# An FFN in strict sequence with full-width down steps, and attention projections issued one chunk ahead

## The edit

The FFN runs one token tile after the other, with single buffers for the transposed activations and the product; the gate and up results have two SBUF buffers, chosen by the weight slab, where they had three in rotation. The down projection takes all four subtiles in one pass of 32 steps with eight matmuls each over eight PSUM banks. In attention the projections of chunk ch + 1 are issued ahead of the recurrence of chunk ch, in two sets of SBUF buffers; a projection's matmul waits for the eviction of its own PSUM bank (two earlier), where it waited for the latest eviction.

```diff
...
-            xqT = [fb(f"xqT{i}", [P, NCT, TTILE], BF16) for i in range(2)]
-            gate_w = [fb(f"gate_w{i}", [P, IW]) for i in range(3)]
-            u_w = [fb(f"u_w{i}", [P, IW]) for i in range(3)]
-            hbuf = [fb(f"hbuf{i}", [P, NSUB, II], F16) for i in range(2)]
+            xqT = fb("xqT", [P, NCT, TTILE], BF16)
+            gate_w = [fb(f"gate_w{i}", [P, IW]) for i in range(2)]
+            u_w = [fb(f"u_w{i}", [P, IW]) for i in range(2)]
+            hbuf = fb("hbuf", [P, NSUB, II], F16)
...
-            hqT = [fb(f"hqT{i}", [P, 2 * P], BF16) for i in range(2)]
...
-            NPAIR = max(1, NSUB // 2)
-            SPP = min(2, NSUB)
-            st = {"gu_te": {}, "rounds_v": {}, "hq_toks": {}, "xqT_toks": {},
-                  "dn_evac": 0, "bank_evac": {}, "buf_free": {}}
-
-            def quant(tt):
+            hqT = [fb(f"hqT{i}", [P, TTILE], BF16) for i in range(2)]
+            for tt in range(NTT):
...
-                if state["xqT_te"].get(alt):
-                    nc.sync.wait_ge(TE.sem, state["xqT_te"][alt])
-                qso.wait(nc.sync, tok)
...
+                nc.sync.wait_ge(TE.sem, state["xqT_te"]) if state["xqT_te"] else None
+                for t_ in xq_toks:
+                    qso.wait(nc.sync, t_)
+                xqT_toks = []
                 for ct in range(NCT):
-                    toks.append(qtr.put(ap2(xqT[alt], ct * TTILE, TTILE),
-                                        sxq[:, ct * P:(ct + 1) * P],
-                                        transpose=True))
-                state["xq_war"][alt] = toks[-1]
-                st["xqT_toks"][tt] = toks
-
-            def gu(tt):
-                alt = tt % 2
-                for t_ in st["xqT_toks"][tt]:
+                    xqT_toks.append(qtr.put(ap2(xqT, ct * TTILE, TTILE),
+                                            sxq[:, ct * P:(ct + 1) * P],
+                                            transpose=True))
+                state["xq_war"][alt] = xqT_toks[-1]
+                for t_ in xqT_toks:
                     qtr.wait(TE, t_)
-                G.wait(V, st["rounds_v"].get(tt - 2, 0))
-                bank_evac = st["bank_evac"]
-                buf_free = st["buf_free"]
                 tern_war = {}
-                gcnt = [0]
+                bank_evac = {}
+                buf_free = {}
+                G.wait(V)
+                TE.wait(V)
...
-                        if (gcnt[0] % 3) in buf_free:
-                            S.wait(G, buf_free[gcnt[0] % 3])
-                        gb = gcnt[0] % 3
-                        gcnt[0] += 1
-                        S.inc(nc.scalar.activation(gate_w[gb][:], psum(bk_g, IW),
-                                                   ACT.Silu,
-                                                   scale=gsc2[alt][:, sub:sub + 1]))
-                        S.inc(nc.scalar.activation(u_w[gb][:], psum(bk_u, IW),
-                                                   ACT.Copy,
-                                                   scale=usc2[alt][:, sub:sub + 1]))
+                        if sb_ in buf_free:
+                            S.wait(G, buf_free[sb_])
+                        S.inc(nc.scalar.activation(gate_w[sb_][:], psum(bk_g, IW),
+                                                   ACT.Silu, scale=gsc[:, sub:sub + 1]))
+                        S.inc(nc.scalar.activation(u_w[sb_][:], psum(bk_u, IW),
+                                                   ACT.Copy, scale=usc[:, sub:sub + 1]))
                         bank_evac[bk_g] = S.c - 1
                         bank_evac[bk_u] = S.c
                         G.wait(S)
-                        G.inc(nc.gpsimd.tensor_mul(
-                            ap2(hbuf[alt], sub * II + iw * IW, IW),
-                            gate_w[gb][:], u_w[gb][:]))
-                        buf_free[gb] = G.c
+                        G.inc(nc.gpsimd.tensor_mul(ap2(hbuf, sub * II + iw * IW, IW),
+                                                   gate_w[sb_][:], u_w[sb_][:]))
+                        buf_free[sb_] = G.c
...
-            def rounds(tt):
...
-            def down(tt):
-                alt = tt % 2
-                shq = scr_hq[alt]
+                for t_ in hq_toks:
+                    qso.wait(nc.sync, t_)
+                dn_war = {}
                 last_hqT = None
-                dn_war = {}
-                for p_ in range(NPAIR):
-                    for t_ in st["hq_toks"][tt][p_ * SPP:(p_ + 1) * SPP]:
-                        qso.wait(nc.sync, t_)
-                    if st["dn_evac"]:
-                        TE.wait(V, st["dn_evac"])
-                    for ic in range(NIT):
-                        hb = ic % 2
-                        guard = dn_war.get((p_, ic - 2), dn_war.get((p_ - 1, NIT - 2 + ic)))
-                        if guard:
-                            nc.sync.wait_ge(TE.sem, guard)
-                        thq = qtr.put(ap2(hqT[hb], 0, SPP * P),
-                                      shq[p_ * SPP * P:(p_ + 1) * SPP * P,
-                                          ic * P:(ic + 1) * P],
-                                      transpose=True)
-                        tds = qtern.put(dslab[hb][:], scr_dT[ic * P:(ic + 1) * P, :])
-                        qtr.wait(TE, thq)
-                        qtern.wait(TE, tds)
-                        for su in range(SPP):
-                            for cw in range(NCW):
-                                inst = nc.tensor.matmul(
-                                    psum(4 + su * NCW + cw, CW),
-                                    ap2(hqT[hb], su * P, P),
-                                    ap2(dslab[hb], cw * CW, CW),
-                                    start=(ic == 0), stop=(ic == NIT - 1))
-                        TE.inc(inst)
-                        dn_war[(p_, ic)] = TE.c
-                        last_hqT = thq
-                    V.wait(TE)
-                    for su in range(SPP):
-                        sub = p_ * SPP + su
-                        ti = tt * NSUB + sub
-                        V.inc(nc.vector.scalar_tensor_tensor(
-                            ap2(xres, ti * C, C), psum(4 + su * NCW, C),
-                            dsc2[alt][:, sub:sub + 1], ap2(xres, ti * C, C),
-                            ALU.mult, ALU.add))
-                    V.wait(V)
-                    st["dn_evac"] = V.c
+                for ic in range(NIT):
+                    hb = ic % 2
+                    if ic >= 2:
+                        nc.sync.wait_ge(TE.sem, dn_war[ic - 2])
+                    thq = qtr.put(hqT[hb][:], shq[:, ic * P:(ic + 1) * P],
+                                  transpose=True)
+                    tds = qtern.put(dslab[hb][:], scr_dT[ic * P:(ic + 1) * P, :])
+                    qtr.wait(TE, thq)
+                    qtern.wait(TE, tds)
+                    if ic == 0:
+                        TE.wait(V)
+                        TE.wait(S)
+                        TE.wait(G)
+                    for sub in range(NSUB):
+                        for cw in range(NCW):
+                            inst = nc.tensor.matmul(
+                                psum(sub * NCW + cw, CW),
+                                ap2(hqT[hb], sub * P, P),
+                                ap2(dslab[hb], cw * CW, CW),
+                                start=(ic == 0), stop=(ic == NIT - 1))
+                    TE.inc(inst)
+                    dn_war[ic] = TE.c
+                    last_hqT = thq
                 state["hq_war"][alt] = last_hqT
-
-            quant(0)
-            for t in range(NTT):
-                gu(t)
-                if t >= 1:
-                    down(t - 1)
-                if t + 1 < NTT:
-                    quant(t + 1)
-                rounds(t)
-            down(NTT - 1)
...
-            k_sb = ab("k_sb", [P, NCT, ACH], F16)
-            v_sb = ab("v_sb", [P, NCT, ACH], F16)
-            sr_sb = ab("sr_sb", [P, NCT, ACH], F16)
+            k_sl = [ab("k_sb0", [P, NCT, ACH], F16)]
+            v_sl = [ab("v_sb0", [P, NCT, ACH], F16)]
+            sr_sl = [ab("sr_sb0", [P, NCT, ACH], F16)]
...
-            for ch in range(NACH):
+            wkv_vdone = {}
+            sig_done = {}
+            kvr_te = {}
+            wo_te = {}
+            bank_free = {}
+
+            def kvr(ch):
+                slot = ch % 2
                 t0 = 16 + ch * ACH
                 cur = ap3(xnT, t0, NCT, TQP, ACH)
                 prv = ap3(xnT, t0 - 1, NCT, TQP, ACH)
-                V.wait(G)
-                S.wait(V)
-                S.wait(G)
-                V.wait(TE)
+                S.wait(V, wkv_vdone.get(ch - 2, 0))
...
-                    if mi > 0 or ch > 0:
-                        V.wait(TE)
+                    V.wait(TE, kvr_te.get((ch, mi - 1), kvr_te.get((ch - 1, 2), 0)))
...
-                        if mi > 0 or ch > 0 or dch >= 2:
-                            TE.wait(V if mi != 2 else S)
```

(153 more changed lines are left out.)

4 lines of the change are left out of this document (removed).

## The computation

```python
x = x + 0.5 * ffn(layernorm(x))
x = x + attn(layernorm(x))
x = x + 0.5 * ffn(layernorm(x))

def ffn(x):     # bitlinear: activations to 8 bits by row, weights ternary
    return bitlinear(silu(bitlinear(x, w_gate)) * bitlinear(x, w_up), w_down)

def attn(x):    # xk, xv, xr: mixes of each token with the one before it
    k, v = xk @ Wk.T, xv @ Wv.T
    sr = sigmoid(xr @ Wr.T)
    return (sr * wkv(w, u, k, v)) @ Wo.T   # wkv: recurrence over tokens
```

## Where the time went without the edit

| | |
|---|---|
| time, median of 3 | 10537.45 us (10537.28 to 10575.0) |
| profiled execution: its own time | 10542.43 us |
| profiled execution: span of the slowest core | 10540.9 us |
| TensorE matmul busy | 4322.4 us (41%) |
| VectorE busy | 2724.3 us (26%) |
| ScalarE busy | 1088.8 us (10%) |
| GpSimd busy | 654.8 us (6%) |
| chain of waits, by engine | PE 32%, DVE 23%, DMA 23%, ACT 8%, SPq 7%, issue 5% |
| down weight loads | 1024 of 256 KB, 2.9 us from issue to landing |
| transposes of the quantised product | 1024, 2.4 us from issue to landing |

### Its profile

The page is one execution under the profiler, slowest core; times in us unless marked ns, Lnnn a source line. Parts: engine busy times, 40 slices in busy tenths (PEclk is TensorE's granted clock), DMA queues, the critical chain, the costliest instruction groups (busy, mean ns, idle before and its releaser), DMA issues.

```text
span 10540.9 us, 52781 instructions; the slowest of 8 cores (10466.9 to 10540.9 us)
## 1 busy us (share of the span) xinstructions
PE 4322.4 (41%) x15621; PEld 1601.3 (15%) x15884; DVE 2724.3 (26%) x2918; ACT 1088.8 (10%) x1633; POOL 654.8 (6%) x524
## 2 busy tenths in 40 slices
PE   0004543315644544224544564223543564223564
PEld 0001211102211211111211211111210221111211
DVE  3332112562011211552111202453211201454201
ACT  0002100111101200112100200111200210111200
POOL 0001100001101100001100100001100110000100
PEclk9999855668857855568856865667855875566865
DMA  8872334003333235002333334102334333301233
GB/s 214 257 236 85 114 105 88 0 6 106 101 105 122 93 105 114 0 0 72 112 105 118 104 96 110 34 0 64 98 103 122 100 100 103 60 0 39 98 102 114
DMA packets 1095136, 976.75 MB, mean 93 GB/s; under 512 B 661968, under 2 KB 924112, under 8 KB 1079760
## 3 DMA queue, kind: packets, MB, share of 16 engines
q1 hardware_dynamic: 1059856, 805.58, 27.5%
q10 hardware_dynamic: 30528, 142.62, 3.6%
q0 software_dynamic: 4480, 25.17, 1.1%
HBM read 671.11 MB, written 167.77 MB: 80 GB/s over the span
## 4 chain that ended last, share of the span: by engine, by line
PE 32%; DVE 23%; DMA 23%; ACT 8%; SPq 7%; issue 5%; another core or an unknown queue 1%; DVEq 0%; ACTq 0%; POOLq 0%; POOL 0%
DMA dslab<-scr_dT 14%; PE psA L467 9%; PE psA L569 9%; PE psA L474 8%; SPq L60 7%; PE psA L705 5%; DVE s2v L510 3%; ACT gate_w L485 3%; ACT u_w L488 2%; DMA scr_hq<-hqb 2%; PE psA L804 1%; DVE hqb L537 1%; DVE lrp L696 1%; DVE oh L733 1%; DMA wbat<-Wg 1%
## 5 line engine op out<-in xcount | busy, mean ns | idle before, releaser
L569 PE MATMUL psA<-dslab,hqT 128*128 128x512 bf16 x4013 | 1783.4, 596 | 1731.7 <-DMA dslab<-scr_dT 1658.1
L467 PE MATMUL psA<-gslab,xqT 128*128 128x512 bf16 x4006 | 999.3, 390 | 1930.0 <-DMA uslab<-scr_uT 1170.4
L581 DVE SCALAR_TENSOR_TENSOR xres<-psA,dsc,xres 128x1024 f32<-128x1024 f32 x64 | 79.2, 1279 | 4315.2 <-PE psA L569 4315.2
L494 POOL TENSOR_TENSOR hbuf<-gate_w,u_w 128x512 f16<-128x512 f32 x512 | 648.6, 1267 | 8108.8 <-ACT u_w L488 8108.8
L474 PE MATMUL psA<-uslab,xqT 128*128 128x512 bf16 x4022 | 972.7, 383 | 4.0
L569 PEld LDWEIGHTS psA<-dslab,hqT 128*128 128x128 bf16 x4096 | 439.6, 124 | 3070.8 <-issue 3042.5
L467 PEld LDWEIGHTS psA<-gslab,xqT 128*128 128x128 bf16 x4096 | 380.1, 99 | 2523.7 <-issue 2151.8
L804 PE MATMUL psA<-woT,rwk 128*128 128x512 bf16 x496 | 143.1, 440 | 1123.7 <-DVE stQ L795 1078.5
L485 ACT ACTIVATE gate_w<-psA,gsc 128x512 f32<-128x512 f32 x512 | 351.9, 687 | 1765.7 <-PE psA L474 1757.7
L474 PEld LDWEIGHTS psA<-uslab,xqT 128*128 128x128 bf16 x4096 | 405.4, 99 | 499.5 <-issue 28.9
L333 DVE TENSOR_SCALAR lnv<-lnv 128x4 f32<-128x4 f32 x24 | 4.1, 170 | 1411.6 <-ACT xqb L323 1411.6
(11 more groups left out here) (207 smaller groups left out, 2921.1 us busy)
## 6 DMA issues: line engine op xcount, KB each, us to landing
dslab<-scr_dT SPq DMA_DIRECT2D x1024, 256.0 KB, 2.9
gslab<-scr_gT SPq DMA_DIRECT2D x128, 1024.0 KB, 5.5
uslab<-scr_uT SPq DMA_DIRECT2D x128, 1024.0 KB, 8.0
scr_hq<-hqb ACTq DMA_DIRECT2D x64, 1024.0 KB, 3.9
wbat<-Wg SPq DMA_DIRECT2D x8, 4096.0 KB, 22.9
wbat<-Wu SPq DMA_DIRECT2D x8, 4096.0 KB, 21.1
wbat<-Wd SPq DMA_DIRECT2D x8, 4096.0 KB, 21.8
xres<-x SPq DMA_DIRECT2D x4, 4096.0 KB, 12.8
```

The source lines that it names most:

```text
L467: inst = nc.tensor.matmul(psum(bk_g, IW), ap2(xqT[alt], ct * TTILE + sub * P, P), ap2(gslab[sb_], ct * IW, IW), start=(ct == 0), stop=(ct ...
L494: G.inc(nc.gpsimd.tensor_mul(ap2(hbuf[alt], sub * II + iw * IW, IW), gate_w[gb][:], u_w[gb][:]))
L569: inst = nc.tensor.matmul(psum(4 + su * NCW + cw, CW), ap2(hqT[hb], su * P, P), ap2(dslab[hb], cw * CW, CW), start=(ic == 0), stop=(ic == ...
```

## Expected

The prediction took a chain of waits, not an engine, to bound the kernel. From 10537 us it took 880 us for eight FFNs and 310 us for attention, giving 9350 us; it forecast 9360 us, range 9120 to 9650 us.

## Measured

Run time went down by 13.0%.

| | before | after |
|---|---|---|
| time, median (8 runs each, same chip) | 10542.82 us | 9171.8 us (9150.46 to 9206.02) |
| ratio, 95% interval | | 0.8699 (0.8679 to 0.8719) |
| span of the profiled core | 10540.9 us | 9171.8 us |
| TensorE matmul busy | 4322.4 us | 3596.1 us |
| granted clock, mean of the slowest core | 0.712 | 0.793 |

The account below looks back on a forecast made before the run.

Parts of the forecast that it names:

- The bound of down: Down projection: a chain of waits, not an engine; two steps take 6.19 us, 1.86 us matmuls plus 4.33 us transfer issue and landing.
- The size of the down term: Down projection: 32 steps of eight matmuls take 120 us a token tile, 76 us less in each of 16 tiles.
- The lost overlap: FFN in strict sequence: quantising and rounding cost 25 us more, the later second rounding 10 to 15 us; 42 us charged per FFN.
- Attention: Attention projections: hidden evictions save 220 us and running the third projection under the recurrence saves 90 us, 310 us in all.
- the eviction waits: Attention: 24 projections per chunk each stop paying 0.68 us of idle TensorE; about 14 us per chunk, 220 us in 16.
- the third projection under the recurrence: Attention: the third projection runs under the recurrence, whose first exponential comes 7.5 us in; 12 times 7.5 us, 90 us saved.
- The other side: Down projection: wider transposes cost double, a tile stays at 197 us, time near 10630 us; slower was given 0.02.

## Review

### Why the prediction was right

The main cause of the 1371 us is the number of transfer rounds in the down projection. A step of it loads one transposed block and one weight block and then runs its matmuls. A tile's down went from 64 steps of four matmuls to 32 of eight, and a step costs the same with eight as with four, about 3.1 us (6.25 and 6.19 us for two). With the narrow steps put back alone the changed kernel took 10592 us, 1410 us more; with the wide steps alone the old kernel took 9259 us, 1293 us less. A table of one tile's down, from the two kernels, a run with half of the down matmuls left out, and a run that did each of them twice in the narrow steps:

| | 4 matmuls in a step | 8 matmuls in a step |
|---|---|---|
| 64 steps | 195 and 201 us, clock 0.57 and 0.55 | 215 us, clock 0.92 |
| 32 steps | 100 us, clock 0.52 | 107 and 108 us, clock 0.94 and 0.92 |

Across a row the time moves by 7 to 8%; down a column it halves. (The time in the matmuls moves far less across a row than their number, too, since the granted clock was higher where they were twice as many: 59.9 us and 65.0 us of them in the 32 steps, 108 to 113 us and 129 us in the 64.)

The bytes of the weights were halved together with the rounds, and no run separates the two. In the down the DMA moved 105 to 110 GB/s before and 111 to 112 GB/s after, so a bound by bandwidth at about 110 GB/s would fit the halving. The traces speak against it: the DMA engines were busy for 0.40 to 0.45 of the stretch, the down with half of its matmuls ran at 121 GB/s, and the first slices of the kernel reached 267 GB/s.

Point by point:

- **The bound of down.** The prediction said that two steps cost one set of matmuls and one round of issue and landing, 1.86 + 4.33 us. This was right: 6.25 us for two steps after, with 1.89 + 4.36 us. The prediction allowed about 4.7 us for the wider transpose, which was 0.3 us too much. The median of the transpose from issue to landing went only from 2.4 to 2.7 us, and its issue stayed at 1.1 us; the weight block, issued behind it, lands last either way. The Trainium skill, DMA: Bandwidth & Descriptors, section "Anatomy of one DMA — SWDGE (gpsimd) path", gives a transfer a fixed part of about 2.0 us beside a part that grows with bytes. That figure is for GpSimd's path. These transfers are issued by SyncE, and here the trace agrees in kind only: twice the bytes cost the transpose 0.3 us in 2.4 us.
- **The size of the down term: the term that was mis-sized most.** The prediction took 120 us a tile, between 133 us at the low clock and 106 us at the high one. Measured were 107 and 108 us (109 us in the mean of 16 tiles), so 88 to 90 us saved a tile and not 76 us, 1410 us and not 1216 us. The mean granted clock of the wide downs was 0.92 and 0.94, so mostly the 2.4 GHz level, with eight matmuls in each 3.1 us; that of the narrow ones was 0.57 and 0.55, so mostly the 1.2 GHz level, with four. The prediction's own high-clock figure, 106 us, was nearly met, in part by luck: its 4.7 us of transfer were too long (16 pairs of 6.25 us make 100 us), and the few pairs that began at the low clock, up to 7.9 us and more, made up for it. The Trainium skill, TensorE: Matmul & The Clock Gate, section "HAM oscillation — how this bites in real kernels", describes short groups of matmuls between waits for DMA after which the clock falls back. The narrow kernel's trace agrees in that its clock was 0.57 and 0.55, but its waits, 1.0 to 1.4 us each, were shorter than those described there. The wide one's waits were as long in sum (2.5 us in a pair of steps in both), and its clock stayed high for most of the stretch.
- **The lost overlap.** The prediction charged 42 us to an FFN for quantising and rounding in strict sequence (its parts, 25 us and 10 to 15 us, make only 35 to 40 us). The runs give about 51 us, the 1410 us of the down less the 1000 us of the whole FFN, divided by eight; the traces of all eight cores give 57 us. Of this, 37 us are the strict sequence: with the down widened alone the kernel saved 1293 us, where the FFN part of the whole change saved 1000 us. Another 15 us are lost with the wide down in either order: the pause between the two downs of an FFN grew from 41.8 to 56.3 us, as the second down waits for four stores instead of two and VectorE first evicts four subtiles instead of two. The term had the right sign and was about a fifth too small.
- **Attention.** The prediction had 220 us for the eviction waits and 90 us for the third projection under the recurrence, 310 us in all. Measured were 371 us: 261 us with the waits changed alone, and so, by subtraction, 110 us for issuing the projections one chunk ahead, give or take some 40 us. The first was small because only the waits themselves were counted, 0.68 us of idle TensorE before a group of eight matmuls; in the trace they sum to 240 us, and all but 6 us of it went. With them gone fewer groups run at the low clock: the matmuls of the three projections took 521.1 us before and 441.2 us with the waits changed alone. Some 20 us of that were lost again in the output projection behind it. The second term, 12 times 7.5 us, was about right in sum, by other numbers: with the waits changed alone VectorE waited 166.9 us for the third projection, about 10.4 us a chunk. In the whole change 40.2 us of that stayed (in the first chunk of each quarter the inputs of the next chunk wait for the third projection to end), and VectorE waited 33.9 us longer for the exponentials, so 93 us were gained.
- **The other side.** The way to a slower kernel, a doubled cost of the wider transpose, did not occur; the transfer round was unchanged (4.33 and 4.36 us).

The errors partly cancel: +194 us in down, -74 us in the overlap, +61 us in attention. They make the 181 us between the 1190 us of the prediction's sum and the measured 1371 us, and must do so, since the overlap was found by subtraction. The final forecast, 9360 us, stood 10 us above the sum of 9350 us without a reason given.

What is not isolated: no run holds the clock fixed, so the clock's own share in down is read from pairs of steps (7.9 us mostly at the low clock against 6.25 us at the high one in the trace of after) and not from an experiment. Rounds and weight bytes were not varied apart from each other.

### What to carry to other kernels

In a double-buffered loop whose step is shorter than the landing of its transfers, count the rounds before the bytes or the matmuls: put more work under each round. The loop's price here was (one set of matmuls + issue + landing) / 2 for each step, (1.86 + 4.33) / 2 us and (1.89 + 4.36) / 2 us. Check what a pipelined order really hides before paying buffers for it; here the reordering was worth 37 us for an FFN. It did not have to be given up for the wide down, as the run with both showed (9259 us with the old attention): the SBUF buffers fitted, and the PSUM banks were shared between the parts at the price of one more wait.

### What the runs showed of the hardware that was not expected

- Work on TensorE was nearly free here because of the clock. In 64 steps of about 3.1 us, twice the matmuls raised the granted clock of down from about 0.56 to 0.92 and cost 15 to 20 us in 200 us; in 32 steps, half the matmuls lowered it to 0.52 and gave back 7 to 8 us in 108 us.
- A change in one stage moved the clock of the next. With the projections made denser, the output projection, behind the 67 us in which TensorE idles, ran slower: some 147.5 us of matmuls became 169.2 us, and 171.2 us in the whole change. Of the four groups of eight matmuls after that idle time up to three took 3.57 us (the 1.2 GHz level), where before, in all chunks but the last, at most the first was slow:

```profile
1875.16 3.57 PE L808 MATMUL psA<-woT,rwk 128*128 128x512 bf16 x8 [67.23 <-DVE stQ L799]
1879.67 3.57 PE L808 MATMUL psA<-woT,rwk 128*128 128x512 bf16 x8 [0.94 <-DVE xres L815]
1884.18 3.57 PE L808 MATMUL psA<-woT,rwk 128*128 128x512 bf16 x8 [0.94 <-DVE xres L815]
1888.70 1.89 PE L808 MATMUL psA<-woT,rwk 128*128 128x512 bf16 x8 [0.94 <-DVE xres L815]
```

This view is the timeline of the kernel with the eviction waits changed alone. Why the first groups stay slow for longer there is open.
